# Layer three's maxima ahead of layer two's sums in an eight-core recommender attention kernel

**Profile.** One profiled execution on the slowest core, in us unless ns is written; L12 is line 12 of the kernel. 1 busy time (PEld: TensorE's weight loads), 2 busy tenths in 40 slices (PEclk: granted clock), 3 DMA queues, 4 the chain that ended last, 5 costly groups with the idle time before them and its releaser, 6 DMA issues.

```text
span 281.4 us, 12465 instructions; the slowest of 8 cores (276.4 to 281.4 us)
## 1 busy us (share of the span) xinstructions
PE 230.1 (82%) x5457; PEld 179.9 (64%) x5457; DVE 214.6 (76%) x432; ACT 179.8 (64%) x398; POOL 133.1 (47%) x166
## 2 busy tenths in 40 slices
PE   5778799998988988988989889889889899866510
PEld 5646577676766766766867767667668677655410
DVE  4431766988988988989889889889899888887450
ACT  0133668767867876777777678668777777773300
POOL 4773535635644654565366456545554532022210
PEclk9999999999999999999999999999999999999555
DMA  3100000000000000000000000000000000000000
GB/s 69 19 18 11 11 12 11 11 10 12 10 10 12 9 11 10 10 13 8 12 10 10 13 10 10 10 10 11 14 8 11 10 2 5 2 2 2 1 1 0
DMA packets 3099, 3.04 MB, mean 11 GB/s; under 512 B 1918, under 2 KB 2060, under 8 KB 3046
## 3 DMA queue, kind: packets, MB, share of 16 engines
q0 software_dynamic: 2112, 1.77, 3.6%
q1 hardware_dynamic: 686, 0.28, 0.6%
q10 hardware_dynamic: 248, 0.20, 0.3%
HBM read 2.24 MB, written 0.00 MB: 8 GB/s over the span
## 4 chain that ended last, share of the span: by engine, by line
DVE 60%; PE 24%; ACT 6%; issue 4%; DMA 1%; POOL 0%; DVEq 0%; ACTq 0%
DVE probs L744 14%; DVE probs L758 12%; DVE top L751 11%; DVE den L732 10%; PE ps_s L439 7%; PE ps_ty L458 5%; DVE inv L738 4%; PE ps_key L393 4%; DVE num_h L772 3%; ACT mix L672 3%; DVE partial L784 3%; PE ps_ty L449 2%; ACT probs L681 2%; PE ps_ty L427 2%; DVE partial_skip L766 1%
## 5 line engine op out<-in xcount | busy, mean ns | idle before, releaser
L247 POOL DMA_INDIRECT tok_main<-in_tables,row_main x44 | 46.7, 1062 | 64.6 <-PE ps_val L404 58.9
L672 ACT ACTIVATE mix<-ps_ty,same 117x312 f32<-117x312 f32 (+1 forms) x132 | 60.6, 514 | 17.0 <-PE ps_ty L427 17.0
L393 PE MATMUL ps_key<-x,key_w 64*64 64x234 f32 (+1 forms) x528 | 66.2, 364 | 0.9 <-ACT x L633 0.9
L751 DVE TENSOR_REDUCE top<-ps_s 103x12 f32<-103x468 f32 (+1 forms) x66 | 42.0, 637 | 31.9 <-PE ps_s L439 31.9
L439 PE MATMUL ps_s<-keys,x 64*39 64x78 f32 x1548 | 48.5, 236 | 14.6 <-DVE probs L758 12.2
L458 PE MATMUL ps_ty<-mix,vals 117*64 117x117 f32 x688 | 45.6, 272 | 14.3 <-ACT mix L672 14.1
L439 PEld LDWEIGHTS ps_s<-keys,x 64*39 64x39 f32 x1548 | 35.9, 114 | 28.8 <-issue 26.7
L633 ACT ACTIVATE keys<-ps_key 128x468 f32<-128x468 f32 (+1 forms) x66 | 37.3, 565 | 21.0 <-PE ps_key L393 21.0
L458 PEld LDWEIGHTS ps_ty<-mix,vals 117*64 117x64 f32 x688 | 36.5, 138 | 21.4 <-issue 20.3
L681 ACT ACTIVATE probs<-probs 103x468 f32<-103x468 f32 (+1 forms) x66 | 39.1, 592 | 15.1 <-DVE probs L758 15.1
L732 DVE TENSOR_REDUCE den<-probs 103x12 f32<-103x468 f32 x66 | 41.5, 629 | 5.6 <-ACT probs L681 5.6
(11 more groups left out here) (86 smaller groups left out, 215.3 us busy)
## 6 DMA issues: line engine op xcount, KB each, us to landing
tok_main<-in_tables,row_main POOLq DMA_INDIRECT x44
tok_rest<-in_tables,row_rest POOLq DMA_INDIRECT x22, 2.5
key_in<-in_w_key ACTq DMA_DIRECT2D x1, 144.0 KB, 3.3
val_in<-in_w_val SPq DMA_DIRECT2D x1, 144.0 KB, 4.0
res_w<-in_wres_t SPq DMA_DIRECT2D x2, 32.0 KB
num_in<-in_num ACTq DMA_DIRECT2D x1, 52.4 KB
fin_in<-in_w_fin SPq DMA_DIRECT2D x1, 41.8 KB
cat_sb<-in_cat SPq DMA_DIRECT2D x1, 27.1 KB
```

The costliest lines, as they stand in the source:

```text
L247: pool.indirect_dma_start(out=tok_main[:, c, t, :], out_offset=None, in_=tab_rows, in_offset=bass.IndirectOffsetOnAxis(ap=row_main[:, c, t ...
L393: last = nc.tensor.matmul(ps_key[half, h * G * TOK:h * G * TOK + groups_in(c) * TOK], key_w[half, n, h, :], tokens_of(n, c)[half], start=T ...
L672: last = nc.scalar.activation(mix[n][:, :, j, 0:groups_in(c), :].rearrange("p n g q -> p g n q"), ps_ty[0:TOK, 0:groups_in(c), TURNED:TURN ...
L751: nc.vector.tensor_reduce(top[n][0:rows].rearrange("p t h j -> p t (h j)"), ps_s[0:rows, :, 0:J * H * F].rearrange("p t (r k) -> p t r k", ...
```

**Old kernel.**

| | before |
|---|---|
| time, median of 3 runs (lowest to highest) | 283.78 us (282.14 to 284.11) |
| profiled execution: its own time / its span | 283.35 us / 281.4 us |
| spans of the 8 cores | 276.4 to 281.4 us |
| TensorE matmul busy | 230.1 us, 82% of the span |
| VectorE busy | 214.6 us, 76% |
| ScalarE busy | 179.8 us, 64% |
| GpSimd busy | 133.1 us, 47% |
| chain that ended last | VectorE 60%, TensorE 24%, ScalarE 6% |
| granted TensorE clock, mean of a core | 0.962 to 0.974 |

**Task.**

```python
# B=2048 rows, F=39 features (13 numbers, 26 categories), E=64, L=3 layers, H=2 heads
def _interact(x, wq, wk, wv, wo, wres):
    Q, K, V = [(x @ w.T).reshape(b, f, H, D) for w in (wq, wk, wv)]
    scores = jnp.einsum('bqhd,bkhd->bhqk', Q, K) / jnp.sqrt(jnp.float32(D))
    attn = jax.nn.softmax(scores, axis=-1)
    out = jnp.einsum('bhqk,bkhd->bqhd', attn, V).reshape(b, f, e)
    return out @ wo.T + x @ wres.T
num_emb = num_features[:, :, None] * W_num[None] + b_num[None]
cat_emb = cat_tables[jnp.arange(NUM_CAT), cat_features]
x = jnp.concatenate([num_emb, cat_emb], axis=1)
for l in range(L):
    x = _interact(x, W_Q[l], W_K[l], W_V[l], W_O[l], W_Res[l])
logits = x.reshape(x.shape[0], -1) @ W_final.T + b_final
return jax.nn.sigmoid(logits.squeeze(-1))
```

**Patch.** VectorE: layer three's sums of `past3` go forward, behind the head sums; `add_heads` goes back behind layer two's subtraction; layer three's maxima and subtraction of `past2` go ahead of layer two's sums, reciprocal and probabilities. TensorE: layer one's scores go ahead of layer two's residual product, and layer three's scores ahead of the next chunk's layer-one keys. ScalarE: the copy of the next chunk's x comes earlier, and the three parts of `spread(0)` stand together, ahead of layer two's exponentials. GpSimd: the second gather of a step no longer waits for `val_done[1]`, and stands ahead of the product for the skip path; so the product with the worth no longer stands behind that wait either.

```diff
--- before.py
+++ after.py
@@ -348,11 +348,9 @@
                     if ahead2:
                         multiply_numbers(ahead2)
                         add_bias(ahead2)
+                    gather_next(i, 1)
                     if past2 is not None:
                         multiply_skip(past2)
-                    if past1 is not None:
-                        pool.wait_ge(val_done[1], past1 + 1)
-                    gather_next(i, 1)
                     if past3 is not None:
                         multiply_worth(past3)
                     if past2 is not None:
@@ -525,12 +523,6 @@
                         wait(*values_taken)
                         project_worth(past3)
                         values_taken = (val_ready[last_l], past3 + 1)
-                    if past2 is not None:
-
-                        wait(*y_taken)
-                        pe.wait_ge(x_ready[1], past2 + 1)
-                        skip_into(1, past2)
-                        y_taken = (x_ready[2], past2 + 1)
                     if this is not None:
 
                         pe.wait_ge(x_ready[0], this + 1)
@@ -538,6 +530,12 @@
                         wait(*scores_taken)
                         score(0, this)
                         scores_taken = (sub_ready[0], this + 1)
+                    if past2 is not None:
+
+                        wait(*y_taken)
+                        pe.wait_ge(x_ready[1], past2 + 1)
+                        skip_into(1, past2)
+                        y_taken = (x_ready[2], past2 + 1)
                     if past2 is not None:
 
                         wait(*turned_taken)
@@ -595,12 +593,6 @@
                         wait(*values_taken)
                         project_values(1, past1)
                         values_taken = (val_ready[1], past1 + 1)
-                    if ahead1 is not None:
-
-                        wait(*keys_taken)
-                        pe.wait_ge(x_ready[0], ahead1 + 1)
-                        project_keys(0, ahead1)
-                        keys_taken = (key_ready[0], ahead1 + 1)
                     if past2 is not None:
 
                         pe.wait_ge(x_ready[2], past2 + 1)
@@ -608,6 +600,12 @@
                         wait(*scores_taken)
                         score(2, past2)
                         scores_taken = (sub_ready[2], past2 + 1)
+                    if ahead1 is not None:
+
+                        wait(*keys_taken)
+                        pe.wait_ge(x_ready[0], ahead1 + 1)
+                        project_keys(0, ahead1)
+                        keys_taken = (key_ready[0], ahead1 + 1)
                     if this is not None:
 
                         pe.wait_ge(val_ready[0], this + 1)
@@ -701,21 +699,18 @@
                         exponentials(0, this)
                     if past1 is not None:
                         take_keys(1, past1)
-                    if past2 is not None:
-                        take_y(1, past2)
-                    if this is not None:
-                        take_values(0, this)
                     if ahead1:
                         take_x(ahead1)
                     if past2 is not None:
+                        take_y(1, past2)
+                    if this is not None:
+                        take_values(0, this)
+                    if past2 is not None:
                         take_keys(2, past2)
                     if this is not None:
-                        spread(0, this, (0,))
+                        spread(0, this)
                     if past1 is not None:
                         exponentials(1, past1)
-                    if this is not None:
-                        spread(0, this, range(1, J))
-                    if past1 is not None:
                         take_values(1, past1)
                     if ahead1 is not None:
                         take_keys(0, ahead1)
@@ -844,8 +839,10 @@
                         subtract(0, this)
                     if past4 is not None:
                         head_logits(past4)
+                    if past3 is not None:
+                        sums(2, past3)
+                    if past4 is not None:
                         head_means(past4)
-                        add_heads(past4)
                     if this is not None:
                         sums(0, this)
                         invert(0, this)
@@ -853,18 +850,18 @@
                     if past1 is not None:
                         maxima(1, past1)
                         subtract(1, past1)
+                    if past4 is not None:
+                        add_heads(past4)
                     if past3 is not None:
-                        sums(2, past3)
                         invert(2, past3)
                     if past2 is not None:
                         skip_logits(past2)
+                        maxima(2, past2)
+                        subtract(2, past2)
                     if past1 is not None:
                         sums(1, past1)
                         invert(1, past1)
                         probabilities(1, past1)
-                    if past2 is not None:
-                        maxima(2, past2)
-                        subtract(2, past2)
 
 
                 dve.wait_ge(fin_loaded, 16 * 2)
```

More of the change, by code:

```diff
@@ L703, in _ @@
                         take_keys(1, past1)
+                    if ahead1:
+                        take_x(ahead1)
                     if past2 is not None:
@@ L707, in _ @@
                         take_values(0, this)
-                    if ahead1:
-                        take_x(ahead1)
                     if past2 is not None:
```

**Effect.** Faster: a run takes 4.4% less time than it did.

| | before | after |
|---|---|---|
| time, median of 4 runs (lowest to highest) | 283.48 us (282.14 to 284.11) | 270.35 us (269.27 to 270.99) |
| ratio, 95% interval | | 0.956 [0.949, 0.963] |
| spans of cores 0 to 3 in the profiled execution | 278.8 to 280.6 us | 265.1 to 267.4 us |
| spans of cores 4 to 7 | 276.4 to 281.4 us | 261.4 to 265.5 us |
| one step in the steady part, median of a core | 10.93 to 11.02 us | 10.10 to 10.11 us |

The gain is in the steady part: on core 1 the first and the sixteenth adding of the heads (15 steps) lie 164.85 us apart before (62.02 to 226.87) and 151.40 after (64.86 to 216.26), 13.4 us less, which is all of the difference of 13.1.

A forecast was written before the change was run, and what follows sets the result against it. VectorE and TensorE together were taken to bound the steady part. About 1.2 us a step saved on VectorE (0.86 and 0.5, at most 0.2 waiting), less 0.45, gave 20 x 0.75 = 15 us: 283.8 to 269 us, range 262 to 279.

The forecast's parts named there:

- The wait of 0.86 us ahead of layer one's maxima goes: VectorE, each step: first scores run beneath layer two's sums, reciprocal and probabilities, so the score bank wait goes, 0.86 us.
- The new round trip, from layer two's subtraction to layer three's maxima, costs at most 0.2 us: VectorE: heads, reciprocal and skip sums, about 0.9 us, fill this trip, leaving at most 0.2 us of waiting.
- GpSimd's product with the worth, moved, frees one probability product, 0.5 us a step: GpSimd's worth product, moved to mid-step, leaves one of VectorE's two probability products alone: 0.5 us less a step.
- TensorE's longer row of work takes back 0.45 us: TensorE's keys, mixing, worth and scores become the longer row; with the residual product's delay, 0.45 us a step is lost.
- the residual product delay the turning of layer two's probabilities: TensorE: the residual product now delays the transposes of layer two's probabilities; counted within the 0.45 us taken back.
- The strongest way to no gain, late scores of layer three: Layer three's scores, behind transposes and values on TensorE, come late; a 0.9 us wait reappears before its maxima, about 284 us.
- The sum, 20 steps at 0.75 us, 269 us: Whole kernel: some 20 steps, each 0.75 us shorter, give 15 us, from 283.8 to 269 us.

**Why the prediction was right, and which of its steps was not.**

Predicted were 269 us, measured 270.4. The main cause of the 13 us: the new orders of VectorE, TensorE and ScalarE take the 0.86 us wait for the shared score bank out of each step, while VectorE's own work in a step stays as long as it was. Its two probability products became 0.90 us shorter (1.10 to 0.65 us each), but the adding of the heads became 0.88 us longer (0.36 to 1.24 on the mean of core 1). The step fell from 10.94 to 10.11 us.

The slowest core decides, and there neither half of the change is enough. With GpSimd's old list and the new orders of the others the step was 9.70 us on one die, but 10.6 to 10.7 on the other, where the signal of layer three's scores came 1.2 us late beside a gather: 277.5 us. With GpSimd's new list alone it was 10.03 us on one die and again 10.6 to 10.7 on the other, where the signal of layer two's scores was late: 280.1 us. With both, no scores that VectorE waits for are late, and all cores step at 10.11.

The shorter products are worth something by themselves: the 10.03 us came with the old wait still there. They were short (0.65 to 0.73 us) in every kernel that changed VectorE's order or GpSimd's list, so how much the hidden wait alone would give is not shown.

- *The wait of 0.86 us ahead of layer one's maxima goes.* Right. The waits for scores fell from 17 to 4 between 60 and 250 us; the first scores run beneath layer two's sums and probabilities.
- *The new round trip, from layer two's subtraction to layer three's maxima, costs at most 0.2 us.* Right in the changed kernel, but by luck: its filling is not long enough, and a stalled operation covers the rest. With that stall removed, 0.37 us of waiting shows. And it holds only where the scores' signal is prompt; with a gather started beside those scores the maxima came 1.4 us after them on one die.
- *GpSimd's product with the worth, moved, frees one probability product, 0.5 us a step.* The size was off. Both products fell, to 0.65 us from 1.10 in the steady part, 0.9 us a step. They did so too in both kernels in which VectorE had its new order and GpSimd its old list (0.65 to 0.67 us); the move on GpSimd was one way to this, not the only one.
- *TensorE's longer row of work takes back 0.45 us.* This is the step that failed, and that its size was near is luck. With only the adding of the heads moved forward in VectorE's order, the step of the changed kernel fell from 10.11 to 9.71 us and the kernel to 264.2. So TensorE's list allowed 9.7. What took back 0.40 us was a stall on VectorE that I had not seen: `add_heads`, which the change put back by some three microseconds, stood under GpSimd's skip and worth products and took 1.40 us where it takes 0.17 at best and took 0.43 in the kernel before (medians). The contention that the probabilities lost had found another victim, ahead of layer three's maxima. Nor did the residual product delay the turning of layer two's probabilities: it was done at 149.35 in the step of core 2 that was read, and TensorE then stood idle until the probabilities were ready, 0.43 us up to 149.79.
- *What the prediction left out:* the gather. It read the second gather's missing wait as a matter of where GpSimd's products land, not as something that reaches TensorE's signals. The trace of before had it already: on cores 0 to 3 the worth's signal came 0.9 us late and that of layer three's scores 0.6 us. There it cost nothing to be seen, since the cores of both dies stepped at 10.93 to 11.02 us.
- *The strongest way to no gain, late scores of layer three.* It did not come to pass in the change, but it is what happens when VectorE's order is changed alone (waits of up to 1.5 us on the die whose signals were prompt, 281.1 us in all), and, by another mechanism, with the gather beside those scores (278.6 us).
- *The sum, 20 steps at 0.75 us, 269 us.* Measured were 270.4, with 13.4 us over 15 steady steps, 0.9 us each on the mean (0.83 by the medians). The larger term and the smaller count offset each other.

The stall agrees with what the Trainium skill says in "SBUF — State Buffer", section "SBUF: two separate sides": VectorE and GpSimd share a pair of ports under an exclusive lock, which a VectorE operation with two SBUF inputs needs against a GpSimd operation that reads SBUF, and the loser waits for the whole instruction. The trace agrees: the adding of the heads took 1.42 us over two GpSimd products and ended 0.03 us after the second. With a gather in place of a product it shows less than a full lock: the second gather takes 1.47 us when a probability product (143.19) started just before it (143.26), and the others 0.99 to 1.02, but with GpSimd's list alone a probability product that started 0.17 us into a gather took its usual 0.65 us, and the gather 1.02.

**What to carry to other kernels.**

When two round trips share one buffer, order the other work so that it fills both, and then look where each small operation of the moved row has landed: one of six elements can cost 1.2 us if it meets the other engine's long product. Look at all cores: two dies at one clock with different steps point to something outside the instruction lists, and the slowest core may hide that half of the chip has gained more. Where a software gather starts just ahead of a signal on the critical path, try it half a microsecond later.

**What the runs showed of the hardware.**

The late signals were not expected. On one die, TensorE's completion signals that fell just behind the start of some of GpSimd's gathers came 0.4 to 1.3 us late (medians of a core; layer one's mixing up to 0.24), most of them at 1.3 to 1.5 us after the gather's start (with the changed kernel's second gather at 0.65), while TensorE itself went on; with the same program and the same distance in time, 0.5 us between the start of the scores and that of the gather, the other die's came within 0.14 us. It was cores 0 to 3 in the profiles of the kernels before and after and on the chip that ran four of the other kernels, and cores 4 to 7 on the chip that ran the remaining two. Not every gather did it: under the first gather of a step the signal of layer two's keys came 0.03 us after their end on both dies, 0.46 us after the gather's start. In the changed kernel too the signal of layer two's scores is 0.42 to 0.47 us late on cores 0 to 3, which costs nothing, since VectorE is at the probabilities then. That the time at which the gather starts is the cause is shown by two kernels that differ in one wait of GpSimd: the gather about 0.4 us later, the signal prompt, 264.6 us for 278.6. By which path a gather holds a signal, what in the chip decides the die, and why some gathers do not do it, stays open.
